# ScalarE writes the upper part of the turned tokens from PSUM, in place of GpSimd's cast

**Profiler page.** One profiled execution on the slowest core, in us unless ns is written; L12 is line 12 of the kernel. 1 busy time (PEld: TensorE's weight loads), 2 busy tenths in 40 slices (PEclk: granted clock), 3 DMA queues, 4 the chain that ended last, 5 costly groups with the idle time before them and its releaser, 6 DMA issues.

```text
span 2194.9 us, 45538 instructions
## 1 busy us (share of the span) xinstructions
PE 1817.9 (83%) x12976; PEld 1351.3 (62%) x12976; DVE 1797.9 (82%) x3794; ACT 1138.9 (52%) x1822; POOL 592.0 (27%) x835
## 2 busy tenths in 40 slices
PE   7123999999999995958988879889889889798897
PEld 7111555555566554746766767667667667676675
DVE  6675888888888873438998988989989989989997
ACT  3000555555555552416655656656556556556565
POOL 3002344444444441031221230321312211302210
PEclk9985999999999997979999999999999999999999
DMA  6002333333333313622322322232323223232322
GB/s 247 14 0 66 106 106 105 102 99 103 101 107 103 108 47 105 185 68 82 95 78 83 88 74 87 85 96 76 99 74 97 78 69 91 80 91 78 102 78 68
DMA packets 162675, 198.58 MB, mean 90 GB/s; under 512 B 18704, under 2 KB 105712, under 8 KB 162272
## 3 DMA queue, kind: packets, MB, share of 16 engines
q1 hardware_dynamic: 158368, 188.17, 28.7%
q0 software_dynamic: 4160, 8.53, 1.4%
HBM read 125.15 MB, written 54.53 MB: 82 GB/s over the span
## 4 chain that ended last, share of the span: by engine, by line
DVE 25%; PE 18%; issue 9%; ACT 2%; DVEq 1%; DMA 1%; POOL 1%; SPq 0%; POOLq 0%; ACTq 0%
DVE s_gh L1641 6%; PE s_ps_d L2009 6%; DVE s_gh L1651 4%; DVE s_fmax L1676 3%; DVE s_h L1656 2%; PE s_ps_c L1923 1%; DVE s_cur L1737 1%; PE s_ps_u L134 1%; PE s_ps_u L136 1%; PE s_ps_u L135 1%; DVE s_cur L1668 1%; DVE s_above L1622 1%; PE s_ps_n L1955 1%; PE s_ps_c L1914 1%; ACT s_h L1793 1%
## 5 line engine op out<-in xcount | busy, mean ns | idle before, releaser
L813 DVE TENSOR_REDUCE a_mx<-a_ps_a 128x2 f32<-128x512 f32 x512 | 328.2, 681 | 73.5 <-PE a_ps_a L975 69.7
L909 ACT ACTIVATE a_ex<-a_ps_s 128x1024 f32<-128x1024 f32 x256 | 261.8, 1023 | 184.8 <-PE a_ps_s L996 181.8
L2009 PEld LDWEIGHTS s_ps_d<-pack,s_h 128*128 128x128 f32 x2048 | 266.0, 198 | 100.8 <-DVE s_h L1656 54.0
L2009 PE MATMUL s_ps_d<-pack,s_h 128*128 128x128 f32 x2048 | 295.9, 289 | 33.7 <-DVE s_h L1656 17.8
L1793 ACT ACTIVATE s_h<-s_ps_u,s_half_ub 128x512 f32<-128x512 f32 x256 | 176.2, 688 | 206.5 <-PE s_ps_u L136 206.5
L1798 ACT ACTIVATE s_th<-s_ps_g,s_half_b 128x512 f32<-128x512 f32 x256 | 174.3, 681 | 121.7 <-PE s_ps_g L136 73.1
L975 PE MATMUL a_ps_a<-a_kz,a_qs 128*128 128x512 f32 x512 | 186.9, 430 | 23.0 <-DMA a_kz<-a_ks 12.6
L1641 DVE SCALAR_TENSOR_TENSOR s_gh<-s_ps_g,s_gate_b,s_h 128x512 f32<-128x512 f32 x256 | 190.4, 744 | 13.1 <-issue 11.7
L996 PE MATMUL a_ps_s<-a_qm,a_kz 128*128 128x256 f32 x1024 | 191.1, 308 | 0.0
L134 PE MATMUL s_ps_g<-s_x_hi,s_gate_hi 128*128 128x512 f32 x256 | 124.3, 486 | 52.9 <-DVE s_gh L1641 30.8
L1011 PE MATMUL a_ps_o<-a_ex,a_vs 128*32 128x256 f32 x2048 | 163.6, 391 | 3.5 <-ACT a_ex L909 1.3
(11 more groups left out here) (325 smaller groups left out, 3902.9 us busy)
## 6 DMA issues: line engine op xcount, KB each, us to landing
s_wide_w<-wide_dram SPq DMA_DIRECT2D x192, 256.0 KB, 3.4
s_rows<-kq_dram SPq DMA_DIRECT2D x96, 256.0 KB, 4.1
stack<-a_halves SPq DMA_DIRECT2D x64, 256.0 KB, 2.0
a_kz<-a_ks SPq DMA_DIRECT2D x256, 64.0 KB, 2.1
a_ks<-stack SPq DMA_DIRECT2D x96, 128.0 KB, 2.7
a_qs<-stack SPq DMA_DIRECT2D x96, 128.0 KB, 2.6
kq_dram<-s_kq_hi SPq DMA_DIRECT2D x32, 256.0 KB, 3.4
kq_dram<-s_kq_lo SPq DMA_DIRECT2D x32, 256.0 KB, 3.5
```

Source lines behind the costliest of these rows:

```text
L813: dve.tensor_reduce(mx[:, r.par, t, 4 * g + 2 * jp:4 * g + 2 * jp + 2], ps_a[place % 2][:, :].rearrange("p (h k) -> p h k", h=2), AX.X, AL ...
L909: act.activation(ex[:, u % 2], ps_s[u % 2][:, :].rearrange("p (j q) -> p j q", j=4), ACT.Exp).then_inc(exped, 1)
L2009: last = pe.matmul(ps_d[:, tiles(t)], h2[:, x % 2, tiles(t)], step(x)[4], start=x == 0 and t == 0, stop=x == STEPS - 1 and t == GROUP - 1, ...
```

**Old kernel.**

| what | value |
|---|---|
| time, median of 3 runs (lowest, highest) | 2208.49 us (2202.17, 2211.93) |
| the profiled execution: time, span | 2197.03 us, 2194.9 us |
| whole span, busy: TensorE, VectorE, ScalarE, GpSimd | 83%, 82%, 52%, 27% |
| stretch 1020 to 2140 us (second layer), busy of 1120 us: TensorE, VectorE, ScalarE, GpSimd | 986, 1025, 680, 244 us |
| GpSimd's cast to `x_hi`, 32 times | 610 ns median |
| GpSimd's subtraction to `x_lo`, 32 times | 1283 ns median |
| ScalarE's copy to `curt`, 32 times | 604 ns median |

**Reference program.**

```python
for j in range(C):                       # C = 2 cycles
    residual = xf
    gate = (xf @ router_W[j] + router_b[j]) / TEMP
    ...                                  # weights: softmax over the top 2 of 6 experts
    h = jnp.einsum('nh,ehi->eni', xf, exp_Wup) + exp_bup[:, None, :]
    h = jax.nn.silu(jnp.einsum('eni,eij->enj', h, exp_Wg) + exp_bg[:, None, :]) * h
    eo = jnp.einsum('eni,eih->enh', h, exp_Wdown) + exp_bdown[:, None, :]
    combined = jnp.einsum('ne,enh->nh', weights, eo)
    s = (xf @ share_Wup + share_bup).reshape(-1, NS, I)      # NS = 2 shared parts
    s = jax.nn.silu(s @ share_Wg + share_bg) * s
    share_out = (s @ share_Wdown + share_bdown).sum(axis=1)
    y = residual + combined + share_out
    y = y * jax.lax.rsqrt(jnp.mean(y * y, axis=-1, keepdims=True) + EPS) * norm_w[j]
    xf = y
```

**Patch.** ScalarE reads the bank `ps_m` twice: first into `x_hi`, then into `curt`. GpSimd waits for both and only subtracts. The wait of TensorE for the bank and for `curt` still goes by the second read.

```diff
@@ second_block, GpSimd
             def halve(r):
 
+                pool.wait_ge(hi_ready, r.b + 1 + BASE)
+                carry_wait(core, pool)
                 pool.wait_ge(read[TURN], r.b + 1 + BASE)
                 carry_wait(core, pool)
-                pool.tensor_copy(x_hi[:, r.side, r.cyc], curt[:, r.side, r.cyc]).then_inc(hi_ready, 1)
-                pool.wait_ge(hi_ready, r.b + 1 + BASE)
                 pool.tensor_tensor(x_lo[:, r.side, r.cyc], curt[:, r.side, r.cyc], x_hi[:, r.side, r.cyc].bitcast(F32),
                                    ALU.subtract).then_inc(lo_ready, 1)
@@ second_block, ScalarE
             def turn(r):
-                move(r, TURN, curt[:, r.side, r.cyc], ps_m[:, :])
+                act.wait_ge(made[TURN], r.b + 1 + BASE)
+                act.activation(x_hi[:, r.side, r.cyc], ps_m[:, :], ACT.Copy).then_inc(hi_ready, 1)
+                act.activation(curt[:, r.side, r.cyc], ps_m[:, :], ACT.Copy).then_inc(read[TURN], 1)
```

**Estimate beforehand.** The prediction took VectorE to set the pace. It summed +0.6 us at the head, nothing per run and no gain from GpSimd to 2209 us, range 2198 to 2219.

**Effect.** The kernel now needs 0.91% less time.

| kernel | median | lowest to highest | ratio to before, 95% interval |
|---|---|---|---|
| before | 2205.33 us (4 runs) | 2199.51 to 2211.93 | |
| with the change | 2185.20 us (4 runs) | 2181.68 to 2188.90 | 0.9909 (0.9879 to 0.9938) |

The profiled execution with the change took 2188.9 us, with a span of 2186.7 us.

The account below looks back on a forecast made before the run.

Parts of the forecast that it names:

- VectorE sets the pace, and the change acts on two engines with room: Second layer's steady stretch: VectorE busy 1025 of 1120 us, ScalarE 680, GpSimd 244; the change touches only the latter two.
- ScalarE's extra read is hidden: ScalarE's 32 added PSUM reads, 19 us of work, fit into gaps: nothing per run, only 0.6 us at the head.
- Taking the cast from GpSimd brings nothing, as nothing on the path waits for GpSimd there: Removing 32 casts of 610 ns, 19.5 us, from GpSimd gains nothing; the lower part ends about when it did.
- The rival, slower because ScalarE passes its extra read on in every run: ScalarE passes 604 ns to TensorE and VectorE in all 32 runs, 19.3 us, giving 2228 us; slower by over 0.5%: 0.09.

**Why the prediction was wrong.**

The main cause of the gain: GpSimd weights and adds each group of fetched token rows earlier against VectorE's router (lines 1620 to 1628, nine small operations that choose the experts), and holds the router's operations much less. The pair used to start 0.1 to 0.5 us ahead of the router; now it starts 2.0 to 3.7 us ahead. Before, the two operations made the router take 4.13 to 4.51 us instead of 2.59 in 14 of the 32 runs of 512 tokens. With the change it takes 3.13 us in 11 of them and 2.59 in 3, which frees 18.7 us on the engine that sets the pace; the pair now holds a wide multiplication (line 1656) instead, at a price of 8.7 us, and a wait of VectorE for TensorE after the router (line 1708) shrinks by 6.0 us. That is 16 us, of a measured 20.1 us in the first comparison and 17.9 us in a second one. In the first pair of traces alone, the steady stretch of the second layer became 13.8 us shorter, 9.5 us of it in VectorE's operations and 4.3 in its waits.

- *VectorE sets the pace, and the change acts on two engines with room.* The first half was right. The second half was true by busy time alone (GpSimd was busy 244 of 1120 us), and misled: an engine with room can still hold another one by what it reads and when. Moved alone to behind the router, with the cast and the single read left as they were, the additions made the kernel before faster by 0.49% (0.32 to 0.67%).
- *ScalarE's extra read is hidden.* Right as far as the traces show. The tanh behind it slipped by the second read and the idle time after it fell from 1.02 to 0.53 us, as worked out. TensorE waited for the copy once, 1.3 us, as it had waited once before, 0.8 us. With the cast put back in its old place and the extra read kept, the kernel took 2204.8 us, 0.24% more than before (0.05 to 0.43%); where these 5.2 us are is open: in the two traces the second layer, from VectorE's first instruction in it to the end, took 1236 us both times, and there the cast held no operation of the router and no wide one.
- *Taking the cast from GpSimd brings nothing, as nothing on the path waits for GpSimd there.* This is the step that failed. It counted only waits on semaphores. The lower part of the tokens indeed had time to spare: TensorE waited for it in neither trace. The prediction even had GpSimd's order 0.6 us earlier behind the cast, but followed it only to the lower part. The cast also stood ahead of two row fetches: in the two traces the third fetch came 6.99 us after GpSimd's preceding addition of results (line 1512) before, 1570.76 to 1577.75, and 6.32 us after it with the change, 1567.12 to 1573.44. GpSimd's wait for the rows behind the last fetch was 0.76 us shorter too (2.94 and 2.18 us), so the weighting came 1.48 us earlier on the same count, and the router, held up by the slower multiplication, 0.58 us later. Where the cast stood decided it: put back ahead of these two fetches it took the whole gain (2204.8 us), and put back behind them it left the kernel at 2186.4 us. Why the rows land sooner was not tried.
- *What a row would have told.* Two comparisons of the same shape, lines 1621 and 1622, took 309 and 758 ns in the mean before. Here the longer duration was a wait that no releaser names. The prediction read waits, and the durations of the instructions that the diff touches, and not those of the engine that sets the pace.
- *The rival, slower because ScalarE passes its extra read on in every run.* It priced this at 19.3 us. It did not show: the kernel with the extra read and the cast in its old place was 5.2 us slower than before, and no wait in the traces carries them.

The traces show the hold as a lock, not as a shared rate: in the trace before, line 1622, a comparison of the router (1.44 us instead of 0.30), began with GpSimd's addition and ended 0.17 us after it. It goes the other way too: with the change GpSimd's weighting (line 1475) took 1.54 us instead of 1.04 where VectorE had begun line 1651, a wide operation with both inputs in SBUF, 0.05 us ahead of it (1577.87 and 1577.92). Operations of VectorE with one input in PSUM kept their time: line 1641 took 734 to 753 ns in all its 256 executions in both traces, those beside a GpSimd operation among them. This would also explain why the pair costs less where it now falls: before, it lay almost wholly on the router, most of whose operations read SBUF twice; with the change the addition's first 0.73 us (1579.74 to 1580.47) went by before the router began, much of it beside line 1699, which reads PSUM and took 0.41 us as it does alone. The Trainium skill, page "SBUF — State Buffer", section "Who interferes with whom", says that a VectorE instruction with two SBUF inputs contends with a GpSimd instruction that reads SBUF, that one with at most one SBUF input outside certain modes does not, and that whoever issues first holds the shared ports for the whole instruction; these rows agree with it.

What stays open: the 4 us between these 16 us and the first measurement lie inside its interval (13.7 to 26.7 us by the ratio), and nothing in the traces names them: they are one execution of each kernel, and in them the steady stretch differs by 13.8 us. Why the fetched rows land sooner is open as well.

**What to carry to other kernels.**

When an operation leaves GpSimd, look at what stands behind it in GpSimd's order, when that will now run, and which VectorE operations with both inputs in SBUF it will meet or miss. A hold between these two engines is no wait in the profile: look for instructions of the same shape with different durations, by the largest beside the median (1439 and 301 ns for line 1622 before). Where a GpSimd operation must fall somewhere, let it meet VectorE operations that read PSUM rather than a chain that reads only SBUF; here simply issuing the fetches ahead of the cast, with nothing else changed, gave 1.43% (1.10 to 1.75%).

**What the runs showed of the hardware beyond that.**

What VectorE pays does not depend on how long its own operation is: it pays what is left of GpSimd's operation when its own begins, less about 0.14 us. In each of the two traces, before and with the change, 38 router and wide operations of VectorE took longer behind a GpSimd operation, from lines of 0.18 us to lines of 0.69 us alone, and each by that remainder less 0.13 to 0.15 us. A 0.30 us comparison that began with 1.27 us of an addition left took 1.44 us (1.14 more); a 0.69 us multiplication that began with 0.71 us of a weighting left took 1.25 us (0.56 more). The three-operand form with two SBUF inputs is held as well: 1.22 us instead of 0.69 when the additions were moved behind the router.
